# Building the one-hots of fetched rows on ScalarE instead of VectorE, in a graph network on one core

### What does this kernel compute?

```python
def _L0_gnn_ref(feat, W1, W2, b, src, dst):
    out_deg = jnp.maximum(segment_sum(ones, src), 1.0)
    in_cnt = segment_sum(ones, dst)
    t1 = feat @ W1
    msg = t1[src] + feat[src] * feat[dst] @ W2
    msg = msg / (jnp.sqrt(out_deg[src]) * jnp.sqrt(out_deg[dst]))[:, None]
    agg = segment_sum(msg, dst)
    embed = jnp.where(in_cnt[:, None] > 0, t1 + agg, 0) + b
    embed = leaky_relu(embed)
    return embed / jnp.maximum(norm(embed), 1e-12)

x = x + _L0_gnn_ref(_layernorm(x), ...)
x = x + _L0_ffn_ref(_layernorm(x)[None], ...)[0]
x = x + _L1_gnn_ref(_layernorm(x), src, dst, edge_type, ...)
x = x + _L1_ffn_ref(_layernorm(x)[None], ...)[0]
```

### Which lines change?

A group is now 5 slots, so that 7 groups fill a block of 35, instead of six groups of up to 6. VectorE's one compare per group goes, with the copy of the targets to 16 bits. ScalarE makes `abs(target - column)` for each slot, 128 columns, with the target as a bias of one value per partition, waits for the five, and then makes `relu(1 - that)` over all 640 columns in place. The place of a group in the order of steps is one step earlier (4 steps ahead of its first use, not 3), at the start of ScalarE's step. The semaphore `s_relw` is merged into `s_relwd`, which makes room for the new `s_off`; waits of 16 on it become 17.

```diff
-SG1 = 6
-PER1 = -(-C // SG1)
+SG1 = 5
...
-        sel1 = Xf[:, o:o + SG1 * P].bitcast(BF16).rearrange("p (h j e t) -> p h j e t", h=2, e=P, t=TWO)
+        sel1 = Xf[:, o:o + SG1 * P].bitcast(BF16).rearrange("p (h j e) -> p h j e", h=2, e=P)
...
+        def picked_at(n):
+
+            i, k = n // (C // SG1), SG1 * (n % (C // SG1))
+            return FIRST + PAIR * i + min(s for s in range(2, PAIR) if k in fetched(s)) - 4
...
                     if k % SG1 == 0:
-                        pe.wait_ge(s_sel, PER1 * i + k // SG1 + 1)
+                        pe.wait_ge(s_sel, n // SG1 + 1)
...
-                        ins = nc.tensor.matmul(psE[:, 1, 0:wide], sel1[:, (PER1 * i + k // SG1) % 2, k % SG1 // TWO, :, k % TWO],
+                        ins = nc.tensor.matmul(psE[:, 1, 0:wide], sel1[:, n // SG1 % 2, k % SG1, :],
                                                ring1[:, n % RG1, at0:at0 + wide],
...
+            def pick_rows(n):
+
+                i, g = n // (C // SG1), n % (C // SG1)
+                if n >= 2:
+                    act.wait_ge(*summed1(SG1 * (n - 1) - 1))
+                k = C * (2 * i + 1) + SG1 * g
+                for j in range(SG1):
+                    nc.scalar.activation(sel1[:, n % 2, j, :], iob[:, :], ACT.Abs, scale=-1.0,
+                                         bias=dstf[:, k + j:k + j + 1]).then_inc(s_off, 1)
+                act.wait_ge(s_off, SG1 * (n + 1))
+                nc.scalar.activation(sel1[:, n % 2, :, :], sel1[:, n % 2, :, :], ACT.Relu, scale=-1.0,
+                                     bias=ones[:, 0:1]).then_inc(s_sel, 1)
...
+                groups = {picked_at(n): n for n in range(FETCHED * C // SG1)}
                 for t in range(STEPS + 58 + PAIR):
                     b, w = t // WINS, t % WINS
+                    if t in groups:
+                        pick_rows(groups[t])
                     if t % 2 == 0 and t // 2 < WINDOWS:
                         counts_out(t // 2)
...
-            def pick_rows(n):
-
-                i, g = n // PER1, n % PER1
-                if n >= 2:
-                    before_last = C * ((n - 2) // PER1) + min(SG1 * ((n - 2) % PER1) + SG1, C) - 1
-                    dve.wait_ge(*summed1(before_last))
-                k = C * (2 * i + 1)
-                m = SG1 // TWO
-                if g == 0:
-                    link(v.tensor_copy(dst1[:, i % 2, :, :].rearrange("p j t -> p (j t)")[:, 0:C], dstf[:, k:k + C]))
-                v.tensor_tensor(sel1[:, n % 2, :, :, :],
-                                dst1[:, i % 2, m * g:m * g + m, :].unsqueeze(2).broadcast_to([P, m, P, TWO]),
-                                ramp[:, 0:P, :].unsqueeze(1).broadcast_to([P, m, P, TWO]), ALU.is_equal).then_inc(s_sel, 1)
```

More of the change, by code:

```diff
@@ L302, in program @@
         o += RG1 * TW // 2
-        sel1 = Xf[:, o:o + SG1 * P].bitcast(BF16).rearrange("p (h j e t) -> p h j e t", h=2, e=P, t=TWO)
+        sel1 = Xf[:, o:o + SG1 * P].bitcast(BF16).rearrange("p (h j e) -> p h j e", h=2, e=P)
         o += SG1 * P
-        dst1 = Xf[:, o:o + PER1 * SG1].bitcast(F16).rearrange("p (h j t) -> p h j t", h=2, t=TWO)
-        o += PER1 * SG1
         spot_q = Xf[:, o:o + RB * (C + 1)].bitcast(F16).rearrange("p (r b k) -> p r b k", r=2, k=C + 1)
@@ L576, in program @@
         s_out = sem("s_out")
-        s_relw = sem("s_relw")
+        s_off = sem("s_off")
         s_relwd = sem("s_relwd")
@@ L747, in load_pair @@
                 if c == 0:
-                    sp.wait_ge(s_relwd, 16)
+                    sp.wait_ge(s_relwd, 17)
                 else:
@@ L787, in _ @@
             windows(1)
-            sp.wait_ge(s_relw, 1)
+            sp.wait_ge(s_relwd, 1)
             sp.dma_start(relw_d.rearrange("(k p) d -> p k d", k=RK), rel_sb[0:RP, :, :]).then_inc(s_relwd, 16)
@@ L896, in unordered @@
                             if layer == 1:
-                                pool.wait_ge(s_relwd, 16)
+                                pool.wait_ge(s_relwd, 17)
                                 pool.indirect_dma_start(u_rel[layer][:, 0:DW], None, relw_d, bass.IndirectOffsetOnAxis(
@@ L998, in aggregate @@
                 if k % SG == 0:
-                    pe.wait_ge(s_sel, FETCHED * PER1 + n // SG + 1)
+                    pe.wait_ge(s_sel, FETCHED * C // SG1 + n // SG + 1)
                 pe.wait_ge(s_po, n + 1)
@@ L1802, in _ @@
                         ins = v.tensor_copy(rel_sb[0:q, k, D:DW], glog[0:q, k:k + 1])
-                    ins.then_inc(s_relw, 1)
+                    ins.then_inc(s_relwd, 1)
                     v.tensor_tensor(dstf[:, :].rearrange("p (b k) -> p b k", k=C), dsti.rearrange("p (b k) -> p b k", k=C),
@@ L1874, in edge_hots @@
                                 ramp[:, 0:P, :].unsqueeze(1).broadcast_to([P, TAKE, P, TWO]), ALU.is_equal).then_inc(s_r, 1)
-            def pick_rows(n):
-                i, g = n // PER1, n % PER1
-                if n >= 2:
-                    before_last = C * ((n - 2) // PER1) + min(SG1 * ((n - 2) % PER1) + SG1, C) - 1
-                    dve.wait_ge(*summed1(before_last))
-                k = C * (2 * i + 1)
-                m = SG1 // TWO
-                if g == 0:
-                    link(v.tensor_copy(dst1[:, i % 2, :, :].rearrange("p j t -> p (j t)")[:, 0:C], dstf[:, k:k + C]))
-                v.tensor_tensor(sel1[:, n % 2, :, :, :],
-                                dst1[:, i % 2, m * g:m * g + m, :].unsqueeze(2).broadcast_to([P, m, P, TWO]),
-                                ramp[:, 0:P, :].unsqueeze(1).broadcast_to([P, m, P, TWO]), ALU.is_equal).then_inc(s_sel, 1)
-            def picked_at(n):
-                i, k = n // PER1, SG1 * (n % PER1)
-                return FIRST + PAIR * i + min(s for s in range(2, PAIR) if k in fetched(s)) - 3
             def one_hots(n):
@@ L2009, in first_pass @@
                     v.memset(t[:, :, :, C:C + 1], 0.0)
-                v.memset(dst1[:, :, PER1 * SG1 // TWO - 1, :], -1.0)
                 v.memset(load3[:, :, :, :, C:C + 1], 0.0)
@@ L2020, in first_pass @@
                     places(0, i)
-                groups = {picked_at(n): n for n in range(FETCHED * PER1)}
                 for t in range(STEPS + 58 + PAIR):
@@ L2025, in first_pass @@
                         features(m)
-                    if t in groups:
-                        pick_rows(groups[t])
                     if t % FOUR == 0 and t // FOUR + 1 < BATCHES:
@@ L2262, in _ @@
             dve.wait_ge(s_td[1], 16 * 3)
-            dve.wait_ge(s_relwd, 16)
+            dve.wait_ge(s_relwd, 17)
             unordered(0)
```

### Where does the old version spend its time?

The page is one execution under the profiler, slowest core; times in us unless marked ns, Lnnn a source line. Parts: engine busy times, 40 slices in busy tenths (PEclk is TensorE's granted clock), DMA queues, the critical chain, the costliest instruction groups (busy, mean ns, idle before and its releaser), DMA issues.

```text
span 3786.6 us, 71040 instructions
## 1 busy us (share of the span) xinstructions
PE 3353.8 (89%) x23981; PEld 2695.2 (71%) x23981; DVE 2751.4 (73%) x8573; ACT 944.2 (25%) x2408; POOL 2533.2 (67%) x2525
## 2 busy tenths in 40 slices
PE   6836999999999999688999999999999999999995
PEld 6734777877777777466777777777777777777774
DVE  8988899998989998366666666666666666666655
ACT  4041344443444443201111111111111111111111
POOL 1002777777777777377777777777777777777770
PEclk9756999999999999799999999999999999999997
DMA  5342566565565655375555555555555555555552
GB/s 146 85 159 61 154 169 164 163 165 159 162 166 162 164 159 160 112 224 141 139 138 138 144 139 139 139 137 144 139 139 138 137 143 141 137 138 144 139 125 71
DMA packets 286472, 542.02 MB, mean 143 GB/s; under 512 B 78816, under 2 KB 191728, under 8 KB 286116
## 3 DMA queue, kind: packets, MB, share of 16 engines
q0 software_dynamic: 133728, 387.52, 39.2%
q1 hardware_dynamic: 132852, 132.94, 11.9%
q10 hardware_dynamic: 19536, 17.02, 1.5%
HBM read 492.60 MB, written 44.66 MB: 142 GB/s over the span
## 4 chain that ended last, share of the span: by engine, by line
PE 30%; DVE 27%; POOL 23%; issue 11%; DMA 6%; ACT 2%; DVEq 0%; SPq 0%; POOLq 0%; ACTq 0%
POOL arena L876 21%; PE psE L1001 6%; DMA arena<-t_d,srci 4%; PE psE L1041 3%; DVE relw L1869 3%; PE psE L1258 3%; PE psE L1277 3%; PE psT L986 2%; PE psY L986 2%; DVE arena L1756 2%; PE psE L1056 2%; DVE X L2001 2%; DVE arena L1844 2%; PE psY L964 2%; DVE X L2003 2%
## 5 line engine op out<-in xcount | busy, mean ns | idle before, releaser
L876 POOL DMA_INDIRECT arena<-t_d,srci x1666 | 1586.8, 952 | 561.2 <-issue 532.5
L929 POOL DMA_INDIRECT X<-t1b_d,srci x840 | 933.8, 1112 | 596.3 <-DMA t1b_d<-arena 277.3
L1001 PE MATMUL psE<-arena 128*128 128x257 f32 x3430 | 1037.7, 384 | 52.7 <-DVE arena L1909 50.8
L1909 DVE TENSOR_TENSOR arena<-arena,psT 128x257 f32<-128x257 f32 x858 | 348.7, 420 | 382.1 <-PE psT L986 209.0
L1909 DVE TENSOR_TENSOR arena<-arena,psY 128x257 f32<-128x257 f32 x857 | 348.7, 420 | 381.7 <-PE psY L986 205.8
L1001 PEld LDWEIGHTS psE<-arena 128*128 128x128 f32 x3430 | 530.2, 190 | 109.1 <-DVE arena L1909 38.0
L1041 PE MATMUL psE<-arena,X 128*128 128x256 bf16 (+1 forms) x3675 | 532.0, 275 | 0.0
L986 PE MATMUL psT<-relw,arena 126*128 126x257 bf16 x2799 | 451.9, 274 | 16.9 <-DVE arena L1900 16.9
L986 PE MATMUL psY<-relw,arena 126*128 126x257 bf16 x2793 | 449.6, 273 | 0.0
L1056 PE MATMUL psE<-X 128*128 128x256 bf16 (+1 forms) x2520 | 403.0, 274 | 37.8 <-DMA X<-t1b_d,srci 28.8
L986 PEld LDWEIGHTS psT<-relw,arena 126*128 126x128 bf16 x2799 | 271.5, 97 | 161.6 <-DVE arena L1900 17.6
(11 more groups left out here) (356 smaller groups left out, 4333.8 us busy)
## 6 DMA issues: line engine op xcount, KB each, us to landing
arena<-types_d SPq DMA_DIRECT2D x245, 220.5 KB
arena<-t_d,srci POOLq DMA_INDIRECT x1666, 3.0
X<-t1b_d,srci POOLq DMA_INDIRECT x840
arena<-acc_d SPq DMA_DIRECT2D x98, 130.0 KB
t1b_d<-arena SPq DMA_DIRECT2D x7, 1347.5 KB, 6.4
arena<-dst_p SPq DMA_DIRECT2D x400, 1.5 KB
arena<-src_p SPq DMA_DIRECT2D x400, 1.5 KB
acc_d<-arena ACTq DMA_DIRECT2D x1, 6370.0 KB, 22.5
```

The source lines that it names most:

```text
L876: pool.indirect_dma_start(gath[:, n % RG, :], None, t2_d, bass.IndirectOffsetOnAxis(ap=srci[:, n:n + 1], axis=0)).then_inc(s_g[n % RG], 16)
L929: pool.indirect_dma_start(ring1[:, n % RG1, :], None, t1b_d, bass.IndirectOffsetOnAxis(ap=srci[:, at:at + 1], axis=0)).then_inc(s_g[n % RG ...
L1001: ins = nc.tensor.matmul(psE[:, b % 2, 0:DW], sel[:, n // SG % 3, k % SG, :], rows_of(n), start=False, stop=(k == C - 1))
L1909: v.tensor_tensor(rows, rows, psR[n % BANKS][:, 0:DW], ALU.mult).then_inc(s_po, 1)
```

### How long did it take before?

| | value |
|---|---|
| time, median of 3 runs | 3798.14 us (3790.42 to 3800.16) |
| profiled execution | 3788.61 us, span 3786.6 us |
| TensorE busy | 3353.8 us (89%) |
| VectorE busy | 2751.4 us (73%) |
| GpSimd busy | 2533.2 us (67%) |
| ScalarE busy | 944.2 us (25%) |

### What was predicted before the run?

The prediction took gathers and TensorE to keep pace in the first pass, VectorE close behind. Its sum was 3798 - 20 + 10 = 3788 us, and 3786 with a little more for less hindered gathers; range 3764 to 3820.

### What happened to the run time?

Run time went up by 0.92%.

The change made the kernel slower: 3827.89 us (median of 4 runs, 3826.17 to 3829.93) against 3794.28 us for the kernel before beside it, 33.6 us between the medians; the ratio on record is 1.0092 (95% interval 1.008 to 1.0105). The prediction was 3786 us, with a range of 3764 to 3820.

What follows compares the result with a forecast made beforehand.

Steps and rivals of the forecast that it cites:

- gathers and TensorE keeping pace: First pass, about 350 to 1600 us: no engine clearly alone in front, with VectorE close behind and room on ScalarE.
- the relief of VectorE: First pass: VectorE loses 144 compares, 80 us; fewer TensorE waits and shorter gathers, together 20 us won.
- ScalarE's load: First pass: differences and ReLUs add 2.84 us per group, 477 us in all, taking ScalarE from 42% to about 80%.
- what ScalarE's order costs: Groups ahead of the FFN input in ScalarE's in-order queue: 0.4 us delay on 24 blocks, 10 us lost.
- The way to the other side: Delays pass round ScalarE, VectorE and TensorE, 1.5 us for most of 49 blocks, no VectorE gain: 3850 us; chance of slower 0.23.

### Why was the prediction wrong?

**Main cause.** The kernel became 33.6 us slower because the one-hots of two of the seven groups per pair of blocks, 2.4 us each, stood on ScalarE ahead of two results that the others wait for: the normalised rows, which VectorE takes, and the input of the feed-forward layer (FFN), which TensorE takes. With only these two groups moved behind the FFN input, and every instruction kept, the kernel took 3786.6 us, 41 us less than the changed one at 3827.9. In the kernel before, 12 small idle operations at the same place in every block, 121 us in all, cost 60.5 us. From 450 to 1300 us, 33 blocks, TensorE's idle time at its matmuls on the FFN input went from 5.1 to 58.9 us, while its other waits at matmuls fell by 29.2 us; the net 24.6 us are about 34 over the pass, an estimate near the measured loss.

**What bounds the pass.** The prediction had gathers and TensorE keeping pace, with VectorE close behind. That held for the kernel before: from 450 to 1300 us GpSimd's busy time (666.2 us) and its gaps of at most 0.6 us each (137.8 + 46.3) fill the 850 us, and TensorE is busy for 802.2. In the changed kernel GpSimd waited for TensorE for 95.4 us of the stretch, up to 2.0 us at a time, and gathers no longer set the pace.

**What the relief of VectorE is worth.** Put at 20 us, and a little more. With no one-hots made by anyone (the sums formed with old ones) the kernel took 3775.2 us against 3797.9 beside it, 22.7 us. The size was right. The prediction had mixed two sources, TensorE's waits for VectorE and shorter gathers. In that kernel the waits for VectorE fell by 15.2 us of 850 and the waits for gathers grew by 14.7, while the mean gather took 1089 ns against 1114, 20.5 us over 820. That speaks for the gathers, but no run separates the two. The 1093 ns of the changed kernel are no sign of relief: with the idle work on ScalarE and all compares still on VectorE the mean was 1092.

**ScalarE's load.** Put at 2.84 us per group and 80% of the pass. One difference took 388 ns and one ReLU 828, by the record near the estimate of 400 and 830, but five differences in a row took 1.57 us and not 2.0, since neighbours overlap. A group took 2.4 us, and ScalarE was busy for 70%. This term was a little too high.

**The step that failed: what ScalarE's order costs.** The prediction put the delay of results behind ScalarE's one-hots at "0.4 us on 24 blocks, 10 us lost". It had named the right place, the FFN input that TensorE wants one step later and already waits for, and gave it slack that it did not have. It counted steps of 1.6 us between the group and its consumer. The chain that matters does not start at the step: ScalarE comes to it late, because it waits for VectorE's residual, and then works through the deviation, the normalised rows and the FFN input, in the timeline of the kernel before with at most 0.45 us of gap. So both factors were too small. The delay is not 0.4 us: TensorE's idle time at these matmuls grew by 1.6 us per block, (58.9 - 5.1) / 33, and the two groups cost 41.3 us in the end, 0.9 us per block. And the blocks are not 24 but 46: the group of step 14 stands in the same chain as that of step 15, so odd and even blocks are both hit, all but the last three. The term of 10 us was 41 us by the place of these two groups alone, and 53 with the rest of ScalarE's work (3827.9 against 3775.2). VectorE's wait for the normalised rows, 82.5 us over the pass where there was none before, the prediction did not name at all.

**The sum as it came out.** Relief: 22.7 us won. The rest of ScalarE's work, by the kernel without one-hots against that with the two groups moved: 11.4 us lost. The place of the two groups: 41.3 us lost. That is 30.0 us slower than the 3797.9 of the kernel before in that series; against the kernel before measured with the changed one, 3794.3, it is 33.6. The sum closes because its terms are differences of the same four medians, and the changed kernel was not measured again in that series, so the 41.3 us are uncertain by some us: by the ratios, 1.0092 and 0.9968, they would be 47.

**The way to the other side.** The prediction named, as its strongest rival, that ScalarE's delays pass round the chain of ScalarE, VectorE and TensorE and cost 1.5 us for most of the 49 blocks, with nothing won from VectorE, 3850 us. The delays did pass on so, and its loss of 52 us is near the 53 measured. Only its second half was wrong, as VectorE's gain was real: with 20 us won it would have said 3830.

**What stays open.** Two engines wait behind the same place. With the two groups put between the normalised rows and the FFN input, VectorE's wait was gone and the kernel still took 3823.9 us, so TensorE's wait suffices for almost all of the loss. With the order FFN input, groups, normalised rows, TensorE's wait at the FFN input was short and the kernel took 3853.1 us, so VectorE's wait, 2.6 us a block there and 1.75 in the changed kernel, can cost as much. In that kernel it showed as waits of TensorE for VectorE's operands, 68.4 us of 850; in the changed kernel these were 12.2, less than the 25.9 before, which speaks for TensorE's own wait as the cause there. With TensorE's work on the FFN input alone put back by one step the kernel took 3822.2 us. The two waits do not simply add, and the share of VectorE's in the changed kernel was not separated. Why 11.4 us remain with the groups moved was not tried either.

The Trainium skill, in "Perfetto Trace Analysis", section "Optimizing Scalar/DVE Operations", says that moving work to ScalarE may make sense when VectorE is saturated. VectorE was busy for 91% here (273.6 us, in a stretch of 300). The runs agree only with the work placed well: 3786.6 us against 3797.9 beside it, and 3827.9 us as it was placed.

### What carries over to other kernels?

Before moving work to an engine with idle time, follow that engine's queue in the timeline: idle time ahead of a chain (here 1.5 us of waiting for VectorE) cannot be used by work that stands behind the wait, and most of what is placed inside the chain is passed on (1.6 us of 2.4 here). Count slack from when the producer can really start, not from program steps, and place the new work right behind the last result that another engine is waiting for. Moving the consumer a step later was no substitute here: 3822.2 us, against 3786.6 with the work moved.

### What did the runs show of the hardware?

Operations of ScalarE that follow each other overlap: recorded at 388 ns each, five 128-column differences with the bias from a column took 1.57 us and four took 1.27, so about 0.30 us from start to start. The Trainium skill gives, in "ScalarE: Activation LUTs", section "What ACT_TABLE_LOAD costs", about 280 ns + 0.833 ns per element for this form and 93 ns of overlap, which is 387 ns and 294 ns; the trace agrees.

ScalarE passes a delay on in full order: in the timeline the FFN input starts only when the one-hots and everything else ahead of it are through, though its own inputs (VectorE's shift) were ready, with 0.4 us of named wait for them over the whole pass against 5.6 before. The Trainium skill says the same in "PSUM — Partial Sum Buffer", section "Engine vs sequencer instructions": the queues of ScalarE, VectorE and GpSimd are strictly first in, first out.
